# Two token-shift mixes move ahead of VectorE's reciprocal, and GpSimd's row stores move behind three low halves

## The chip, the cores and the metric

The kernel runs on one core of a Trainium2 chip. The metric is the device time of one execution in microseconds. A core has five engines with a queue each: TensorE (PE: matmuls), VectorE (DVE), ScalarE (ACT), GpSimd (POOL) and SyncE (SP, which issues DMAs). They run in parallel and wait for one another by semaphores.

## The reference, cut to what matters

Two layers on a sequence of 4096 tokens with 256 channels. The first is an RWKV block, the second a mixture of 8 experts beside a shared expert:

```python
x = x + layernorm(attn(layernorm(x)))      # attn: time mixing and channel mixing
x = x + layernorm(ffn(layernorm(x)))       # ffn: shared GEGLU + the argmax expert's GEGLU

# in attn, time mixing
xn = layer_norm(x, ln1_g, ln1_b);  xx = token_shift(xn)
xk = xn*mix_k + xx*(1-mix_k);  xv, xr alike
k, v = xk @ Wk.T, xv @ Wv.T;   sr = sigmoid(xr @ Wr.T)
rwkv = sr * wkv(time_decay, time_first, k, v)   # y = (e1*aa + e2*v) / (e1*bb + e2), scanned over tokens
x = x + rwkv @ Wo.T
# then channel mixing: relu(xk2 @ Wk_ffn.T)**2 @ Wv_ffn.T, gated by sigmoid(xr2 @ Wr_ffn.T)
```

## The kernel before

The sequence is cut into 16 chunks of 256 tokens. A step `i`, from -1 to 17, works on several chunks at once: time mixing of chunk `i` (`c0`), channel mixing of chunk `i-1` (`c1`), the shared expert and the routing of chunk `i-2` (`c2`), and the end of the shared expert and the storing of rows of chunk `i-3` (`c3`). It also normalizes and mixes the input of chunk `i+1`. Steps 6 to 13 are a hardware loop of an even and an odd step; the others are written out. After the steps a second stage takes 39 slots of routed rows through the experts. Each engine has its own `step` function, so the order of each engine's work is the order in which the calls stand there, written by hand.

Matmuls that need accuracy run as three fp16 products: a value is split into a high half (a ScalarE copy to fp16) and a low half (the difference, fp16). The names that matter here, with their lines:

- `halo` (L1002, DVE) copies the last column of the chunk before into `xnT`; it waits for both activations of `xnT_norm` (L663, ACT), which wait for PE's transposes.
- `delta_of` (L1506, POOL) is the difference of neighbouring columns of `xnT`; it waits for `halo`.
- `mix0` (L1008, DVE) makes `mixed[m]` = `delta` * a per-channel factor + `xnT`, two instructions for each of m = 0 (key), 1 (value), 2 (receptance). `mix_hi` (L785, ACT) and `mix_lo` (L1559, POOL) make its two halves, which PE's projections of the next step read.
- `gate` (L1150 to L1158, DVE) picks each token's expert: maxima and their indices, a cast (L1155) and a comparison.
- `den_r` (L1075), `num` (L1090), `divide` (L1080, a reciprocal) and `rw` (L1095, all DVE) end the `wkv` division. PE's `output` (L562) waits for `rw`. `den` and `now` are other names of `mixed[0]` and `mixed[1]`: `den_r` and `num` read them.
- `x3_gate`, `x3_sum` (L1113, L1118), `x2_sum` (L1102), three pairs of moments (L989, L992) and `shared` (L1203: `gu`) follow on DVE. PE's first projection of the next step waits for the third `shared` of a step.
- `sh_hi` (L778, ACT) and `sh_lo` (L1553, POOL) are the halves of `gu`.
- `scatter` (L1594, POOL) stores a chunk's rows by two indirect DMAs; `offsets` (L1498, POOL) and `x1_sum` (L1132, DVE) of the same step wait until they have landed, since they write the same buffer. `inverse1` (L1465 to L1475, POOL) stands behind `offsets`, and `ln2` (L669, ACT) waits for it; PE transposes what `ln2` writes, behind its key and value projections.
- `late_lo`, `early_lo` (L983, DVE) split expert weights; an odd step has two of them, an even step one.

Of the kernel before, what the change touches and what calls it, by code (L numbers as in the profile page):

```python
# [38 lines left out]
def wait(eng, sem, value):  # L39


    if not isinstance(value, int) or value > 0:
        eng.wait_ge(sem, value)


def build(nc, a):
    ctx = ExitStack()
    with ctx:
# [8 lines left out]
        def S(name):  # L57
            if name not in sems:
                sems[name] = ctx.enter_context(nc.semaphore(name))
            return sems[name]  # L60
# [572 lines left out]
        def _(act):  # L633
# [57 lines left out]
            def step(i, p, h):  # L691
# [68 lines left out]
                def sigmoid():  # L760
                    if on(c1):
                        wait(act, S("r2_mm"), c1 + 1)
                        wait(act, S("x1"), TT * c1)

                        act.activation(gate_r[:], yp[0][:], ACT.Tanh, scale=0.5 / WS).then_inc(S("sig"), 1)
# [8 lines left out]
                def sh_hi(g):  # L774
                    if on(c2):
                        wait(act, S("gu"), PAIRS * c2 + g + 1)
                        wait(act, S("sh_dn_mm"), c2)
                        act.activation(sh_s[:, 0, 2 * g:2 * g + 2, :], gu[g % GUS][:],  # L778
                                       ACT.Copy).then_inc(S("sh_hi"), 1)
# [69 lines left out]
                square(2)  # L849
                square(3)  # L850
                sigmoid()
                sh_hi(0)
                sh_hi(1)
                if at_step(i, NC + 1):
                    first_slot()
                late_hi()
                mix_hi(0)
                early_hi()
                mix_hi(1)
                own(2)  # L860
                gelu(2)
                mix_hi(2)
                if last:
                    sh_hi(2)
                gelu(3)
# [94 lines left out]
        def _(dve):  # L960
# [42 lines left out]

            def mix0(c, b, m):
                x = xnT[b]
                wait(dve, S("delta"), c + 1)
                for k in range(CT):
                    dve.scalar_tensor_tensor(out=mixed[m][:, k, :], in0=delta[:, k, :],  # L1008
                                             scalar=vec[:, MK + m, k:k + 1], in1=x[:, k, 0:CH],
                                             op0=ALU.mult, op1=ALU.add).then_inc(S("mix"), 1)  # L1010
# [185 lines left out]
            def step(i, p, h):  # L1196
# [75 lines left out]
                if on(c0):  # L1272
                    den_old(c0)
                    num_old(c0)
                    den_now(c0)
                own(0)
                if on(c2) and not at_step(i, NC + 1):
                    gate(c2)
# [1 line left out]
                    den_r(c0)  # L1280
                    num(c0)
                if on(i + 1):
                    halo(xnT, i + 1, 1 - p, "halo", "xnT")
                if on(c0):
                    divide(c0)
                late_lo(late_now(i, p, h))
                if on(i + 1):
                    mix0(i + 1, 1 - p, 0)
                if on(c0):
                    rw(c0)  # L1290
                if on(i + 1):
                    mix0(i + 1, 1 - p, 1)
                if on(c1):
                    x3_gate(c1)
                if on(i + 1):
                    carry(i + 1)
                if on(c1):
                    x3_sum(c1)
                if on(i + 1):
                    mix0(i + 1, 1 - p, 2)  # L1300
                own(1)
                if on(c0):
                    x2_sum(c0, p)
# [140 lines left out]
        def _(pool):  # L1444
# [84 lines left out]
            def step(i, p, h):  # L1529
# [83 lines left out]
                inverse0()  # L1613
                now_of()
                delta_of()
                scatter(c3, 1 - p)
                scatter_expert_input()
                sh_lo(0)
                mix_lo(0)
                mix_lo(1)  # L1620
                sh_lo(1)
                inverse2()
                offset2()
                inverse1()
                mix_lo(2)
                sh_lo(2)
                inverse3()
                sh_lo(3)
# [60 lines left out]
```

## Time and profile before

| | us |
|---|---|
| three runs | 1026.13, 1027.78, 1030.36 (median 1027.78) |
| the profiled execution | 1025.36 |
| its span, first to last instruction | 1023.5 |
| busy in the span: PE, DVE, ACT, POOL | 931.3, 743.4, 587.2, 577.4 |

The profile comes from one execution. Its span is the time from the first to the last instruction; the remaining 1.9 us of that execution lie around it. The chunk steps take the span up to about 690 us, the slots the rest. A matmul's recorded duration includes its passage through the array, so that back-to-back matmuls overlap in the record: 0.27 us each, one every 0.11 us.

### The profile page before, as it was taken

The page shows a single profiled execution, that of the slowest core. Times are in us where ns is not written, and L with a number is a line of the kernel's source. Part 1 is how long each engine was busy: PE and PEld are TensorE (multiplying, and loading weights), DVE is VectorE, ACT ScalarE, POOL GpSimd, SP SyncE. Part 2 cuts the span into 40 slices and gives each one's busy share as a digit, 9 for nine tenths or more (in the row PEclk, how much of TensorE's full clock was granted, in tenths as well). Part 3 has the DMA queues.
Part 4 walks back from the last instruction along what each step waited for, and adds up shares of the span by engine and source line. Part 5 has one row for each costly group of instructions (what it writes and reads, how often), then busy time and mean ns, then how long its engine had stood idle before and what let it go on. Part 6 is the DMA issues. An engine that isn't in the chain of part 4 may idle for free.

```text
span 1023.5 us, 28016 instructions
## 1 busy us (share of the span) xinstructions
PE 931.3 (91%) x9734; PEld 838.2 (82%) x9734; DVE 743.4 (73%) x1653; ACT 587.2 (57%) x1014; POOL 577.4 (56%) x800
## 2 busy tenths in 40 slices
PE   3387999999999999999999999779999999999994
PEld 2266888888888888888888888668999999999994
DVE  5989999999999999999999894523444444444442
ACT  4477768768768768768768756323333333333331
POOL 5445757755756756756757632443554555554553
PEclk9687999999999999999999999989999999999997
DMA  7113151251251251251252248466876788486510
GB/s 236 62 53 110 45 207 52 94 207 51 96 208 49 95 205 45 99 205 46 98 205 93 84 156 283 164 222 213 273 259 228 232 294 270 144 275 196 176 55 22
DMA packets 87338, 156.36 MB, mean 153 GB/s; under 512 B 5549, under 2 KB 68142, under 8 KB 82160
## 3 DMA queue, kind: packets, MB, share of 16 engines
q1 hardware_dynamic: 35760, 72.74, 20.8%
q10 hardware_dynamic: 46960, 65.89, 19.8%
q0 software_dynamic: 4560, 16.98, 4.3%
q8 instruction: 33, 0.54, 0.2%
q14 instruction: 25, 0.20, 0.1%
HBM read 178.35 MB, written 50.51 MB: 224 GB/s over the span
## 4 chain that ended last, share of the span: by engine, by line
PE 59%; DVE 25%; issue 8%; DMA 2%; POOL 2%; ACT 2%; SPq 1%; ACTq 1%; DVEq 0%; POOLq 0%
PE up L342 12%; PE up L344 11%; PE up L343 11%; DVE mixed L1008 6%; PE yp L342 6%; PE yp L344 6%; PE yp L343 6%; DVE stats L989 2%; DVE arena L983 2%; PE tp L351 2%; DVE er L1080 1%; DVE gu L1203 1%; PE yp L549 1%; PE yp L546 1%; DVE x L1102 1%
## 5 line engine op out<-in xcount | busy, mean ns | idle before, releaser
L342 PE MATMUL up<-mix_s,arena 128*128 128x128 f16 x1248 | 211.1, 219 | 1.6 <-DMA arena<-w_split 1.6
L343 PE MATMUL up<-mix_s,arena 128*128 128x128 f16 x1248 | 211.1, 219 | 0.0
L344 PE MATMUL up<-mix_s,arena 128*128 128x128 f16 x1248 | 211.1, 219 | 0.0
L342 PE MATMUL up<-xf_s,arena 128*128 128x256 f16 x512 | 140.3, 274 | 2.8 <-issue 1.7
L343 PE MATMUL up<-xf_s,arena 128*128 128x256 f16 x512 | 140.3, 274 | 0.0
L344 PE MATMUL up<-xf_s,arena 128*128 128x256 f16 x512 | 140.3, 274 | 0.0
L1654 POOL TENSOR_TENSOR kf_s<-ex,kf_s 128x512 f16<-128x512 f32 x78 | 90.1, 1156 | 85.2 <-ACT kf_s L942 85.1
L1425 DVE SCALAR_TENSOR_TENSOR ex<-up,ex 128x512 f32<-128x512 f32 x78 | 54.0, 692 | 101.9 <-ACT ex L936 101.4
L342 PEld LDWEIGHTS up<-mix_s,arena 128*128 128x128 f16 x1248 | 122.1, 98 | 2.0 <-DMA arena<-w_split 1.8
L343 PEld LDWEIGHTS up<-mix_s,arena 128*128 128x128 f16 x1248 | 122.1, 98 | 0.4
L344 PEld LDWEIGHTS up<-mix_s,arena 128*128 128x128 f16 x1248 | 122.1, 98 | 0.0
L936 ACT ACTIVATE ex<-up 128x512 f32<-128x512 f32 x78 | 45.9, 588 | 105.0 <-PE up L344 54.6
L942 ACT ACTIVATE kf_s<-ex 128x512 f16<-128x512 f32 x78 | 49.2, 630 | 80.1 <-DVE ex L1425 74.2
L1008 DVE SCALAR_TENSOR_TENSOR mixed<-delta,vec,xnT 128x256 f32<-128x256 f32 x96 | 93.6, 1016 | 1.2 <-POOL delta L1506 1.2
L1553 POOL TENSOR_TENSOR sh_s<-gu,sh_s 128x512 f16<-128x512 f32 x64 | 78.5, 1229 | 17.7 <-ACT sh_s L778 17.4
L1559 POOL TENSOR_TENSOR mix_s<-mixed,mix_s 128x512 f16<-128x512 f32 x48 | 64.6, 1346 | 42.2 <-ACT mix_s L785 42.2
L342 PE MATMUL yp<-arena,kf_s 128*128 128x256 f16 x312 | 85.1, 273 | 0.7 <-issue 0.7
L344 PE MATMUL yp<-arena,kf_s 128*128 128x256 f16 x312 | 85.0, 273 | 0.0
L343 PE MATMUL yp<-arena,kf_s 128*128 128x256 f16 x312 | 85.0, 273 | 0.0
L342 PE MATMUL yp<-arena,sh_s 128*128 128x256 f16 x256 | 71.6, 280 | 8.2 <-POOL sh_s L1553 8.2
L1506 POOL TENSOR_TENSOR delta<-xnT 128x512 f32<-128x512 f32 x16 | 16.6, 1039 | 102.9 <-DVE xnT L1002 102.9
L344 PE MATMUL yp<-arena,sh_s 128*128 128x256 f16 x256 | 71.6, 280 | 0.0
(228 smaller groups left out, 2902.2 us busy)
## 6 DMA issues: line engine op xcount, KB each, us to landing
arena<-w_split ACTq DMA_DIRECT2D x117, 1024.0 KB
arena<-in_W SPq DMA_DIRECT2D x24, 1024.0 KB, 6.3
w_split<-arena SPq DMA_DIRECT2D x24, 1024.0 KB, 8.9
rows<-routed_rows ACTq DMA_DIRECT2D x39, 261.0 KB, 2.9
routed_rows<-x_in SPq DMA_DIRECT2D x8, 650.0 KB, 6.4
normed<-routed_rows ACTq DMA_DIRECT2D x39, 128.0 KB, 2.6
x_in<-in_x SPq DMA_DIRECT2D x16, 256.0 KB, 2.8
x_res<-in_x SPq DMA_DIRECT2D x16, 256.0 KB, 2.7
```

The costliest lines, as they stand in the source:

```text
L342: pe.matmul(out, stat(0), mov(0), start=first, stop=False)
L343: pe.matmul(out, stat(0), mov(1), start=False, stop=False)
L344: return pe.matmul(out, stat(1), mov(0), start=False, stop=last)
L351: m = pe.transpose(bank[:, k, t * P:(t + 1) * P], src[:, t, k * P:(k + 1) * P], ident[:])
L936: act.activation(slot_g[q], up[2 * q][:].rearrange("p k n -> p (k n)"), ACT.Gelu, scale=1 / WS).then_inc(S("slot_gelu"), 1)
L942: act.activation(slot_h[b][:, 0, q * FT // 2:(q + 1) * FT // 2, :], slot_g[q].rearrange("p (f n) -> p f n", n=P), ACT.Copy).then_inc(S("sl ...
L983: dve.scalar_tensor_tensor(out=cut[m % 2][:, 1, :], in0=raw[m], scalar=WS, in1=cut[m % 2][:, 0, :], op0=ALU.mult, op1=ALU.subtract).then_i ...
L1008: dve.scalar_tensor_tensor(out=mixed[m][:, k, :], in0=delta[:, k, :], scalar=vec[:, MK + m, k:k + 1], in1=x[:, k, 0:CH], op0=ALU.mult, op1 ...
L1425: dve.scalar_tensor_tensor(out=slot_g[q], in0=up[2 * q + 1][:].rearrange("p k n -> p (k n)"), scalar=HS / WS, in1=slot_g[q], op0=ALU.mult, ...
L1553: pool.tensor_tensor(sh_s[:, 1, 2 * g:2 * g + 2, :], gu[g % GUS][:], sh_s[:, 0, 2 * g:2 * g + 2, :], ALU.subtract).then_inc(S("sh_lo"), 1)
L1559: pool.tensor_tensor(mix_s[m][:, 1], mixed[m][:], mix_s[m][:, 0], ALU.subtract).then_inc(S("mix_lo"), 1)
L1654: pool.tensor_tensor(hs[:, 1], slot_g[q].rearrange("p (f n) -> p f n", n=P), hs[:, 0], ALU.subtract).then_inc(S("slot_h_lo"), 1)
```

## The change

Three queues get another order; no arithmetic changes. On VectorE, `halo` moves up, to just behind `den_now` and ahead of `gate`. The key's and value's mixes move ahead of `divide`, with two waits that keep `den` and `now` from being overwritten early. The receptance's mix and the copy `carry` follow `rw`, ahead of `x3_gate`. On ScalarE the high halves are interleaved: `mix_hi(0)`, `sh_hi(0)`, `mix_hi(1)`, `sh_hi(1)`, and `mix_hi(2)` moves ahead of `gelu(2)`. On GpSimd, `mix_lo(0)`, `mix_lo(1)` and `sh_lo(0)` move ahead of `scatter`, and `mix_lo(2)` moves ahead of `inverse2`.

```diff
@@ ACT, in step
                 sigmoid()
+                mix_hi(0)
                 sh_hi(0)
+                mix_hi(1)
                 sh_hi(1)
                 if at_step(i, NC + 1):
                     first_slot()
                 late_hi()
-                mix_hi(0)
                 early_hi()
-                mix_hi(1)
+                mix_hi(2)
                 own(2)
                 gelu(2)
-                mix_hi(2)
@@ DVE
             def mix0(c, b, m):
                 x = xnT[b]
+                if m == 0:
+                    wait(dve, S("denominator"), 4 * c - 1)
+                if m == 1:
+                    wait(dve, S("num"), c)
                 wait(dve, S("delta"), c + 1)
@@ DVE, in step
                     den_now(c0)
+                if on(i + 1):
+                    halo(xnT, i + 1, 1 - p, "halo", "xnT")
                 own(0)
                 if on(c2) and not at_step(i, NC + 1):
                     gate(c2)
                 if on(c0):
                     den_r(c0)
                     num(c0)
                 if on(i + 1):
-                    halo(xnT, i + 1, 1 - p, "halo", "xnT")
+                    mix0(i + 1, 1 - p, 0)
+                    mix0(i + 1, 1 - p, 1)
                 if on(c0):
                     divide(c0)
                 late_lo(late_now(i, p, h))
-                if on(i + 1):
-                    mix0(i + 1, 1 - p, 0)
                 if on(c0):
                     rw(c0)
                 if on(i + 1):
-                    mix0(i + 1, 1 - p, 1)
+                    mix0(i + 1, 1 - p, 2)
+                    carry(i + 1)
                 if on(c1):
                     x3_gate(c1)
-                if on(i + 1):
-                    carry(i + 1)
-                if on(c1):
                     x3_sum(c1)
-                if on(i + 1):
-                    mix0(i + 1, 1 - p, 2)
@@ POOL, in step
                 delta_of()
-                scatter(c3, 1 - p)
                 scatter_expert_input()
-                sh_lo(0)
                 mix_lo(0)
                 mix_lo(1)
+                sh_lo(0)
+                scatter(c3, 1 - p)
                 sh_lo(1)
+                mix_lo(2)
                 inverse2()
                 offset2()
                 inverse1()
-                mix_lo(2)
                 sh_lo(2)
```

On VectorE, in the middle of a step, the rows stood as follows before (`mixed<-mixed,ex` is `den_now`, `xnT<-xnT` is `halo`, `best` to `onehot` are `gate`, `er<-er,mixed` is `den_r`, `val<-mixed,dist` is `num`, `mixed<-delta` are the mixes, `val<-val,er` is `rw`):

```order
L1070 TENSOR_TENSOR mixed<-mixed,ex 128x512
L1150 MAX best<-tp 128x8 x2
L1153 MAX_INDEX best_at<-best,tp 128x8 x2
L1155 CAST best_f<-best_at 128x2
L1158 TENSOR_SCALAR onehot<-iota_e,best_f 128x8 x2
L1075 SCALAR_TENSOR_TENSOR er<-er,mixed 128x512
L1090 TENSOR_TENSOR val<-mixed,dist 128x512
L1002 COPY xnT<-xnT 128x2
L1080 RECIPROCAL er<-er 128x512
L1008 SCALAR_TENSOR_TENSOR mixed<-delta,vec,xnT 128x256 x2
L1095 TENSOR_TENSOR val<-val,er 128x512
L1008 SCALAR_TENSOR_TENSOR mixed<-delta,vec,xnT 128x256 x2
```

The copy is now the first of them and four mixes stand ahead of the reciprocal. The same place in the changed kernel, whose lines here are four higher:

```order
L1074 TENSOR_TENSOR mixed<-mixed,ex 128x512
L1002 COPY xnT<-xnT 128x2
L1154 MAX best<-tp 128x8 x2
L1157 MAX_INDEX best_at<-best,tp 128x8 x2
L1159 CAST best_f<-best_at 128x2
L1162 TENSOR_SCALAR onehot<-iota_e,best_f 128x8 x2
L1079 SCALAR_TENSOR_TENSOR er<-er,mixed 128x512
L1094 TENSOR_TENSOR val<-mixed,dist 128x512
L1012 SCALAR_TENSOR_TENSOR mixed<-delta,vec,xnT 128x256 x4
L1084 RECIPROCAL er<-er 128x512
L1099 TENSOR_TENSOR val<-val,er 128x512
L1012 SCALAR_TENSOR_TENSOR mixed<-delta,vec,xnT 128x256 x2
```

So `rw` now follows the reciprocal at once, and everything from the first maximum on stands behind the copy. On GpSimd, in the same stretch, the rows were these before (`delta` is the difference, `routed_rows` the scatter, `sh_s` and `mix_s` the low halves, `inv<-mv` the start of an inverse):

```order
L1506 TENSOR_TENSOR delta<-xnT 128x512
L1594 DMA routed_rows<-rows,row_of 35840x780 x2
L1553 TENSOR_TENSOR sh_s<-gu,sh_s 128x512
L1559 TENSOR_TENSOR mix_s<-mixed,mix_s 128x512 x2
L1553 TENSOR_TENSOR sh_s<-gu,sh_s 128x512
L1465 TENSOR_TENSOR inv<-mv,eps_ws 128x2
```

And in the changed kernel, in the same place:

```order
L1507 TENSOR_TENSOR delta<-xnT 128x512
L1560 TENSOR_TENSOR mix_s<-mixed,mix_s 128x512 x2
L1554 TENSOR_TENSOR sh_s<-gu,sh_s 128x512
L1595 DMA routed_rows<-rows,row_of 35840x780 x2
L1554 TENSOR_TENSOR sh_s<-gu,sh_s 128x512
L1560 TENSOR_TENSOR mix_s<-mixed,mix_s 128x512
L1466 TENSOR_TENSOR inv<-mv,eps_ws 128x2
```

The two indirect DMAs moved behind three low halves, and the receptance's low half moved ahead of the inverses.

## Rows read from the trace of the kernel before

**Rows 1.** The chain of work that ended last: shares of the span by engine.

```profile
PE 59%; DVE 25%; issue 8%; DMA 2%; POOL 2%; ACT 2%; SPq 1%; ACTq 1%; DVEq 0%; POOLq 0%
```

**Rows 2.** Busy us by engine in steps 8 and 9, PEclk, DMA share, GB/s.

```profile
310.20:347.69 37.49, 36.99 (x311) 32.61 (x312) 35.40 (x80) 29.97 (x50) 26.13 (x36) 1.00 0.27 91
347.69:387.20 39.51, 37.22 (x311) 32.58 (x311) 37.43 (x81) 28.94 (x53) 26.20 (x36) 1.00 0.39 140
```

**Rows 3.** PE's waits from 103 to 566 us: total us, times, longest.

```profile
PE up L342 <- DVE gu L1203: 13.7, 12, 1.7
PE yp L562 <- DVE val L1095: 4.1, 6, 0.8
```

**Rows 4.** Timeline of DVE in step 8: start us, us, engine, line, instruction.

```profile
330.19 0.17 DVE L1150 MAX8 best<-tp 128x8 f32<-128x8 f32 x1
...
330.89 0.17 DVE L1155 CAST best_f<-best_at 128x2 f32<-128x2 uint32 x1
...
332.57 0.16 DVE L1002 COPY xnT<-xnT 128x2 f32<-128x2 f32 x1
332.64 3.35 DVE L1080 RECIPROCAL er<-er 128x512 f32<-128x512 f32 x1
335.90 2.17 DVE L1008 SCALAR_TENSOR_TENSOR mixed<-delta,vec,xnT 128x256 f32<-128x256 f32 x2
```

**Rows 5.** Timeline of POOL in step 8.

```profile
332.89 1.04 POOL L1506 TENSOR_TENSOR delta<-xnT 128x512 f32<-128x512 f32 x1 [5.53 <-DVE xnT L1002]
...
335.61 0.98 POOL L1594 DMA_INDIRECT routed_rows<-rows,row_of  x1 [0.30 <-issue]
336.60 1.17 POOL L1553 TENSOR_TENSOR sh_s<-gu,sh_s 128x512 f16<-128x512 f32 x1
338.93 1.16 POOL L1559 TENSOR_TENSOR mix_s<-mixed,mix_s 128x512 f16<-128x512 f32 x1 [1.15 <-ACT mix_s L785]
```

**Rows 6.** Timeline of ACT in step 8.

```profile
331.05 1.04 ACT L663 ACTIVATE xnT<-tp,vec 128x256 f32<-128x256 f32 x2
...
338.23 0.62 ACT L785 ACTIVATE mix_s<-mixed 128x512 f16<-128x512 f32 x1
```

**Rows 7.** Timeline of PE: the output projection in steps 8 and 9.

```profile
340.08 1.89 PE L562 MATMUL yp<-w_o,val 128*128 128x256 f32 x8
...
378.34 1.99 PE L562 MATMUL yp<-w_o,val 128*128 128x256 f32 x8 [0.66 <-DVE val L1095]
```

**Rows 8.** Timelines of ACT and DVE in step 9.

```profile
368.49 1.03 ACT L663 ACTIVATE xnT<-tp,vec 128x256 f32<-128x256 f32 x2
...
369.82 0.17 DVE L1150 MAX8 best<-tp 128x8 f32<-128x8 f32 x1
...
377.61 0.68 DVE L1095 TENSOR_TENSOR val<-val,er 128x512 f32<-128x512 f32 x1
```

**Rows 9.** Timeline of DVE: the first mix of step 8 by itself.

```profile
335.90 0.39 DVE L1008 SCALAR_TENSOR_TENSOR mixed<-delta,vec,xnT 128x256 f32<-128x256 f32 x1
```

**Rows 10.** Timeline of DVE in step 0, POOL idle during the two mixes.

```profile
38.05 0.78 DVE L1008 SCALAR_TENSOR_TENSOR mixed<-delta,vec,xnT 128x256 f32<-128x256 f32 x2
38.75 0.69 DVE L1095 TENSOR_TENSOR val<-val,er 128x512 f32<-128x512 f32 x1
```

**Rows 11.** Timelines of DVE and POOL near 619 us: a cast beside a difference.

```profile
619.08 1.08 DVE L1175 CAST row_of<-row_f 128x2 uint32<-128x2 f32 x1
...
618.98 1.15 POOL L1553 TENSOR_TENSOR sh_s<-gu,sh_s 128x512 f16<-128x512 f32 x1
```

**Rows 12.** Landing of the scatter's DMAs: in step 9, then over the whole trace.

```profile
DMA to landing us min/median/max: 6.3/6.5/6.7
...
DMA to landing us min/median/max: 3.0/6.1/10.5
```

**Rows 13.** Timelines of POOL and ACT at the end of step 9.

```profile
387.01 0.20 POOL L1465 TENSOR_TENSOR inv<-mv,eps_ws 128x2 f32<-128x2 f32 x1
...
388.81 1.09 ACT L669 ACTIVATE normed<-x,inv 128x256 f32<-128x256 f32 x2 [0.98 <-POOL inv L1475]
```

## The prediction

> **What bounds the kernel now.** I read the chain of waits first: PE has 59% of it and DVE 25% [rows 1]. So in the chunk steps these two hand the path to each other. Then I read two neighbouring steps of the loop, 8 and 9 [rows 2]. PE is busy for about 37 us in both, at full clock, but step 8 takes 37.49 us and step 9 takes 39.51. PE alone would need about 37.0 a step, so the odd step holds some 2.4 us of waits and the even one 0.5. The waits of PE say where they are: from step 2 to step 14 there are 13.7 us for DVE's `gu` at the end of a step (12 times, up to 1.7) and 4.1 us for `rw` ahead of the output projection (6 times, about 0.7) [rows 3]. Odd steps end with the 1.7, even ones with about 0.5; the `rw` wait belongs to odd steps, and in step 8 the output projection starts without one [rows 7]. Removing every one of these waits would bring 17.8 us. More than that PE cannot give back in these steps.
>
> DVE is late at a step's end because its mixes are long: the two key mixes of step 8 took 2.17 us together [rows 4], while the first alone took 0.39 [rows 9] and a pair beside an idle POOL 0.78, with the next instruction 0.70 after the pair's start [rows 10]. The long one meets POOL's `sh_lo`, 336.60 to 337.77, and ends with it; the short one ran beside an indirect DMA, 335.61 to 336.59 [rows 5]. So a mix is held by a POOL difference and not by the scatter. The reciprocal is not held: `delta` ran for 1.04 us inside its 3.35 [rows 4, 5].
>
> **What the change does, part by part.** I work on the clock of steps 8 and 9, counted from where PE is, because PE's order is the same and DVE meets PE in the middle of each step.
>
> *The copy.* `xnT` is complete at 331.05 + 1.04 = 332.09 in step 8 [rows 6]. DVE reached the place where the copy now stands at 330.19 [rows 4]. So in an even step DVE now waits 1.9 us there, with `gate`, `den_r`, `num`, the mixes, the reciprocal and `rw` queued behind. In step 9 `xnT` is there at 369.52 and DVE comes at 369.82 [rows 8]: no wait, because the odd step's second weight split makes DVE later.
>
> *Up to the mixes.* In step 8 `gate`, `den_r` and `num` took from 330.19 to the copy at 332.57, that is 2.38 us, and the instruction behind the copy started 0.07 after it [rows 4]. Even step: copy at 332.13, first maximum at 332.20, mixes at 334.58. Odd step: copy at 369.82, mixes at 372.27.
>
> *`delta` loses its cover.* It started 0.32 us after the copy and took 1.04 [rows 4, 5], beside the reciprocal. Now it runs beside `gate`, from 332.45 to 333.49. The cast comes 0.70 after the first maximum [rows 4], at 332.90. A cast that met a POOL difference took 1.08 instead of the 0.17 of [rows 4], and ended as the difference did [rows 11]. So this cast waits 0.59 us; the bounds are nothing and 0.59. I take 0.59, since the start of `delta` is set by the copy and comes first. The first mix then starts at T0 = 335.17 in the even step and 372.86 in the odd one.
>
> The Trainium skill ("SBUF — State Buffer", section "Who interferes with whom") says the same against the change: copies and casts may use the port pair that VectorE shares with GpSimd, and whoever issues first keeps it for the whole instruction. By that rule the sum is the one below, -7.0 us; were the cast free, each step would be 0.59 us shorter and the sum -14.1.
>
> *The four mixes.* POOL has nothing to do after `delta` until ScalarE's high half, so they run at 0.70 a pair [rows 10]: 1.40, against 2.17 for the first two before. The reciprocal follows, T0+1.40 to T0+4.75.
>
> *POOL beside the reciprocal.* The key's mixes end at T0+0.78. ScalarE started its high half 0.16 after they ended (338.07, 338.23) and took 0.62, and POOL followed 0.08 later [rows 4 to 6]: `mix_lo(0)` starts at T0+1.64. Three differences of 1.16 in a row, less 0.05 of overlap each, end at T0+5.05. `rw` reads two SBUF tensors as the mixes do. It wants to start at T0+4.75 and is held 0.3 us; bounds are nothing, and 1.16 if it met a whole difference. I take 0.3. It ends near T0+5.65, and PE started 0.05 after it in step 9 [rows 7, 8]: output projection at T0+5.70.
>
> *What PE then waits.* Even: 340.87 instead of 340.08, 0.79 us more; the 0.5 at the end goes. Odd: PE is free at 378.34 - 0.66 = 377.68 [rows 7] and starts at 378.56, a wait of 0.88 instead of 0.66.
>
> *Behind `rw`.* The receptance's mixes fall beside the scatter, where one took 0.39 [rows 9]; before they met two differences. `carry` may be held up to one indirect DMA (0.98 [rows 5]). DVE then waits for the output projection itself, sums and takes two pairs of moments, and `gu` is ready more than 1 us before PE wants it. That spare time is what hides `carry`, the later `inverse2` (POOL) and the reordered high halves (ScalarE, 30 of 37 us busy [rows 2]). So the 1.7 and the 0.5 at the steps' ends go whole. SP's queue is not passed: its loads and stores wait for `x1`, `normed` and the weight splits, none of which moves across it.
>
> *The sum.* Even step: +0.79 - 0.48 = +0.31. Odd step: -1.70 + 0.22 = -1.48. A pair: -1.17. Mixes for a next chunk stand in the odd steps 3 to 13 and the even steps 4 to 14, six pairs: -7.0 us. Steps 0 to 2 are filling steps; I count them at nothing, within 1.5 us of it either way (a pair is worth 1.2). Steps 15 to 17 have no mixes, and the slots are untouched. The profiled execution took 1025.36 (span 1023.5), so 1018.4; the median of the runs shown is 2.4 higher, and on that basis the forecast is **1020.8 us**.
>
> **The rivals.** *Nothing is held* (0.18): cast and `rw` run free. Then `rw` ends at 340.01 in the even step, and PE waits nothing; odd 0.07. A pair gives -0.48 - 1.70 - 0.59 = -2.77, six -16.6: 1011. For it: the two holds are worked out to a few tenths, and small shifts could undo them. Against it: the cast of [rows 11].
>
> *`rw` meets a whole difference* (0.17): 0.86 more in every step, a pair +0.55, six +3.3: 1031, and 1026 when it is half of that. For it: three differences in a row leave POOL no pause, and ScalarE need only be 0.3 us late. It cancels the gain from 0.6 us more per step on.
>
> *The later scatter* (0.16; the rival on the slower side). `offsets` waits for the landing, and `inverse1` and `ln2` stand behind it. In the odd step the first DMA is issued near 378.2, the second at 379.6. From `inverse1`'s start to `ln2`'s end it took 2.9 us (387.01 to 389.90 [rows 13]); PE wants the result behind the key and value projections, about 388.1. So a landing later than 5.6 us after issue costs PE what lies beyond. Step 9 showed 6.3 to 6.7 while weights were moving, the trace up to 10.5 [rows 12]. At 6.5: 0.9 a pair, 1026. It turns the change slower from 6.8 us on, by over 0.5% from 7.6, and 10.5 would give about 1050. Against it: 3.0 is seen too, and the scatter's new place is at the end of the weight traffic. I give half of this to a result within 0.5% and half to slower.
>
> *It changes nothing* (0.04): DVE's order does not set PE's waits. Against it stand the waits in [rows 3].
>
> **How the numbers follow.** A measurement of this kernel can tell about 0.5% (5.1 us) from no change. The forecast has 0.45, with its own range 1016 to 1025; of it nearly all is beyond 5.1 us, some is not. Faster: 0.44 + 0.18 = 0.62. Same: the rest of the forecast, `rw` 0.15, scatter 0.08, nothing 0.04, together 0.28. Slower: scatter 0.08 and the far end of `rw` 0.02, 0.10. The range 1011 to 1028 leaves out the far ends of `rw` and of the scatter.
>
> **What would show it.** In the changed profile: (1) DVE idle about 1.9 us ahead of the copy L1002 in even steps, for ScalarE's `xnT`, none in odd ones; (2) the cast L1159 near 0.76 us; (3) the key's and value's mixes near 0.39 each; (4) low halves of 1.16 inside the reciprocal, `rw` 0.3 longer; (5) PE's waits for `gu` gone, for `val` about 0.8 in every step; (6) no wait of POOL or DVE for a landing; steps of 37.8 and 37.9 us. I am wrong if PE waits for `normed2`'s transposes, if `rw` takes over 1.3 us, or if `gu` still ends last.

## The result, and the profile after

The changed kernel takes 1023.39 us in the median of six runs (1021.9 to 1025.26); six runs of the kernel before gave 1029.99. The ratio is 0.9952, interval 0.9933 to 0.9971: about 5 us faster, and the interval excludes no change. (The two medians alone lie 6.6 us apart, but the kernel before had medians from 1026.1 to 1030.0 in its four sets of runs, so the ratio with its interval is the better figure.) A later measurement of the same kernel gave 0.9963 (0.9949 to 0.9978). The forecast was 1020.8 in a range of 1011 to 1028. The time is in the range; the sum behind it is not what happened, as the stages show.

Two neighbouring steps of the changed kernel, from reciprocal to reciprocal, with busy us by engine (PE, weight loads, DVE, ACT, POOL), PEclk, DMA share and GB/s. [rows 2] cut elsewhere in a step, so only the sum of a pair compares:

```profile
335.00:372.68 37.68, 37.14 (x314) 32.85 (x313) 35.40 (x82) 30.29 (x52) 26.35 (x35) 1.00 0.28 98
372.68:410.17 37.49, 36.71 (x311) 32.45 (x310) 33.38 (x81) 28.60 (x51) 26.33 (x35) 1.00 0.39 139
```

A pair is 75.2 us instead of 77.0. Cut where [rows 2] are, at the key's projection, the even step takes 37.49 us as before and the odd one 37.67 instead of 39.51. What PE waits for from 105 to 575 us has one line left, against the two of [rows 3]:

```profile
PE yp L562 <- DVE val L1099: 11.0, 13, 3.3
```

The waits for `gu` are gone; those for `rw` are in every step now, and one of them is 3.3 long. The middle of step 8 on VectorE, to be read beside [rows 4] (the wait before an instruction and its releaser stand in brackets):

```profile
330.51 0.17 DVE L1002 COPY xnT<-xnT 128x2 f32<-128x2 f32 x1 [1.86 <-ACT xnT L663]
...
331.29 0.61 DVE L1159 CAST best_f<-best_at 128x2 f32<-128x2 uint32 x1
...
333.42 1.67 DVE L1012 SCALAR_TENSOR_TENSOR mixed<-delta,vec,xnT 128x256 f32<-128x256 f32 x4
335.00 3.35 DVE L1084 RECIPROCAL er<-er 128x512 f32<-128x512 f32 x1
338.38 0.74 DVE L1099 TENSOR_TENSOR val<-val,er 128x512 f32<-128x512 f32 x1
339.04 0.87 DVE L1012 SCALAR_TENSOR_TENSOR mixed<-delta,vec,xnT 128x256 f32<-128x256 f32 x2
```

On GpSimd in the same stretch, beside [rows 5]:

```profile
330.84 1.04 POOL L1507 TENSOR_TENSOR delta<-xnT 128x512 f32<-128x512 f32 x1 [4.09 <-DVE xnT L1002]
335.03 2.28 POOL L1560 TENSOR_TENSOR mix_s<-mixed,mix_s 128x512 f16<-128x512 f32 x2 [3.15 <-ACT mix_s L785]
337.27 1.16 POOL L1554 TENSOR_TENSOR sh_s<-gu,sh_s 128x512 f16<-128x512 f32 x1
...
338.74 1.31 POOL L1595 DMA_INDIRECT routed_rows<-rows,row_of  x1 [0.16 <-issue]
```

The three low halves fill the reciprocal and end 0.08 us behind it (338.43 and 338.35); `rw` and the receptance's mixes then run beside the first indirect DMA and keep nearly their free length. PE's output projection in steps 8 and 9, beside [rows 7]:

```profile
339.17 1.99 PE L562 MATMUL yp<-w_o,val 128*128 128x256 f32 x8 [0.54 <-DVE val L1099]
376.84 0.91 PE L562 MATMUL yp<-w_o,val 128*128 128x256 f32 x3 [0.78 <-DVE val L1099]
```

Landing of the stores (us, least, median, most) in steps 8 and 9, and from 105 to 575 us, beside [rows 12]:

```profile
DMA to landing us min/median/max: 3.2/3.7/4.4
...
DMA to landing us min/median/max: 3.0/3.5/4.6
```

**Where the time came from and went.** I cut each trace at three places that all kernels have: the output projection of step 3, that of step 15, and the issue of the first slot's weights (L901 in most). The slots follow. Worked out from those three rows of each trace, in us, with the measured ratio:

| kernel | start to step 3 | steps 3 to 15 | step 15 to slots | slots | ratio to before |
|---|---|---|---|---|---|
| before | 147.6 | 460.5 | 65.3 | 350.1 | 1 |
| changed | 151.4 | 449.3 | 69.5 | 353.3 | 0.9952 (0.9933 to 0.9971) |
| changed, again | 151.2 | 449.3 | 69.5 | 350.4 | 0.9963 (0.9949 to 0.9978) |
| e1_fill | 147.7 | 449.3 | 69.8 | 351.3 | 0.9933 (0.9913 to 0.9954) |
| e2_tail | 153.3 | 449.3 | 67.0 | 353.9 | 0.9967 (0.9954 to 0.998) |
| e3_halo | 151.9 | 448.6 | 69.4 | 351.1 | 0.9947 (0.9928 to 0.9965) |
| e4_dve | 155.5 | 477.1 | 68.2 | 352.7 | 1.0273 (1.025 to 1.0297) |
| e6_first | 153.4 | 460.3 | 65.0 | 352.3 | 1.0042 (1.0021 to 1.0063) |
| e7_act | 152.1 | 497.6 | 69.4 | 350.5 | 1.0459 (1.0434 to 1.0483) |
| e9_pool | 152.6 | 453.8 | 65.3 | 350.2 | 0.9977 (0.9958 to 0.9995) |
| e10_space | 149.2 | 450.6 | 65.3 | 350.1 | 0.9948 (0.9932 to 0.9964) |
| e8_best | 148.2 | 445.6 | 66.3 | 350.9 | 0.9869 (0.9846 to 0.9891) |

The change wins 11.2 us in the twelve steps from 3 to 15, and loses 3.8 while the pipeline fills and 4.1 while it drains. The four executions whose order is the same in steps 3 to 15 (changed, changed again, e1_fill, e2_tail) agree there to 0.03 us. The slots, which no kernel here touches, took 350.1 to 353.9 without any order in it (the changed kernel itself 353.3 and 350.4). The start varies by 2 us between kernels that are alike up to there (151.4 and 153.3), with a granted clock of 0.90 and 0.83 from 60 to 100 us. Differences of 3 us and less are therefore read from the stages, not from totals.

The loss at the start, in step 2 (before, DVE and POOL):

```profile
103.52 3.35 DVE L1080 RECIPROCAL er<-er 128x512 f32<-128x512 f32 x1
106.78 0.78 DVE L1008 SCALAR_TENSOR_TENSOR mixed<-delta,vec,xnT 128x256 f32<-128x256 f32 x2
107.48 0.68 DVE L1095 TENSOR_TENSOR val<-val,er 128x512 f32<-128x512 f32 x1
...
104.78 1.16 POOL L1553 TENSOR_TENSOR sh_s<-gu,sh_s 128x512 f16<-128x512 f32 x1
```

and after (DVE, then POOL and PE):

```profile
100.42 0.17 DVE L1002 COPY xnT<-xnT 128x2 f32<-128x2 f32 x1 [1.60 <-ACT xnT L663]
...
107.00 3.34 DVE L1084 RECIPROCAL er<-er 128x512 f32<-128x512 f32 x1
110.38 1.70 DVE L1099 TENSOR_TENSOR val<-val,er 128x512 f32<-128x512 f32 x1
...
109.27 2.27 POOL L1554 TENSOR_TENSOR sh_s<-gu,sh_s 128x512 f16<-128x512 f32 x2
...
112.13 3.39 PE L562 MATMUL yp<-w_o,val 128*128 128x256 f32 x8 [3.33 <-DVE val L1099]
```

Before, `rw` ended at 108.16 and PE came to the projection at 108.77; now `rw` ends 3.9 us later, and PE waits 3.3. Two things make up the 3.9. First, the reciprocal starts 3.5 us later, because the copy waits 1.6 for ScalarE, the gate is held a little, and four mixes stand ahead. In the steady steps the change pays for this by freeing the mixes from the low halves; the key's two, ahead of `rw`, took 2.17 us there [rows 4]. In step 2 nothing ahead of `rw` was held: with no store ahead of it, the shared expert's low half ran inside the reciprocal (104.78), and the two mixes took 0.78. That they no longer stand between the reciprocal and `rw` gives back only 0.6. Second, no store separates the low halves now, so a fourth one follows the third and `rw` meets it whole: 1.70 instead of 0.68, which is 1.0 of the 3.9. In e10_space, where `rw` is free (0.69), PE still waits 2.3 at this place. Behind the wait the granted clock is 0.83 from 110 to 120 us, where it was 1.00 before, and the eight matmuls take 3.39 us instead of 1.89: part of them ran at 1.2 GHz and not at 2.4.

The loss at the end, in step 16 (POOL, then DVE):

```profile
633.24 1.16 POOL L1554 TENSOR_TENSOR sh_s<-gu,sh_s 128x512 f16<-128x512 f32 x1 [18.99 <-ACT sh_s L778]
634.57 1.04 POOL L1595 DMA_INDIRECT routed_rows<-rows,row_of  x1 [0.17 <-issue]
635.91 2.74 POOL L1595 DMA_INDIRECT routed_rows<-rows,row_of  x1 [0.30 <-issue]
...
643.51 1.78 DVE L1136 SCALAR_TENSOR_TENSOR rows<-gate_r,inv,x_res 128x256 f32<-128x256 f32 x2 [1.47 <-DMA routed_rows<-rows,row_of]
```

There the store stands behind a low half that waits 19 us for ScalarE, and `x1_sum` waits for its landing. That is part of the loss; e2_tail below separates it.

### The profile page after: what moved, and what is told of

Read it like the earlier page. It is cut to its first block, busy times and chain, and to the rows that moved or that the text cites. A ratio compares the mean times of both kernels' runs of the same rounds, so it can differ in the third digit from the quotient of the medians.

```text
span 1023.5 us, 28050 instructions
## 1 busy us (share of the span) xinstructions
PE 932.7 (91%) x9734; PEld 839.7 (82%) x9734; DVE 719.4 (70%) x1653; ACT 587.0 (57%) x1014; POOL 587.9 (57%) x800
## 4 chain that ended last, share of the span: by engine, by line
PE 60%; DVE 17%; issue 8%; ACTq 6%; ACT 4%; POOL 2%; DMA 2%; DVEq 0%; POOLq 0%
PE up L342 12%; PE up L344 12%; PE up L343 12%; PE yp L342 6%; PE yp L343 6%; PE yp L344 6%; DVE er L1084 5%; PE yp L562 3%; ACTq L881 2%; DVE mixed L1012 2%; PE tp L351 1%; DVE arena L983 1%; DVE val L1099 1%; ACTq L901 1%; ACTq L884 1%
## 5 line engine op out<-in xcount | busy, mean ns | idle before, releaser
L1560 POOL TENSOR_TENSOR mix_s<-mixed,mix_s 128x512 f16<-128x512 f32 x48 | 57.9, 1222 | 55.7 <-ACT mix_s L785 55.7
L342 PE MATMUL yp<-arena,sh_s 128*128 128x256 f16 x256 | 72.8, 284 | 10.4 <-POOL sh_s L1554 10.4
L771 ACT ACTIVATE gu<-up 128x512 f32<-128x512 f32 x64 | 36.8, 596 | 69.8 <-PE up L344 60.2
L343 PE MATMUL yp<-arena,sh_s 128*128 128x256 f16 x256 | 72.8, 284 | 0.0
L344 PE MATMUL yp<-arena,sh_s 128*128 128x256 f16 x256 | 72.5, 283 | 0.0
```

The source lines that it names most:

```text
L342: pe.matmul(out, stat(0), mov(0), start=first, stop=False)
L343: pe.matmul(out, stat(0), mov(1), start=False, stop=False)
L344: return pe.matmul(out, stat(1), mov(0), start=False, stop=last)
L771: act.activation(gu[g % GUS][:], up[(3 + 2 * g) % 4][:], ACT.Gelu, scale=1 / WS).then_inc(S("gelu"), 1)
L1560: pool.tensor_tensor(mix_s[m][:, 1], mixed[m][:], mix_s[m][:, 0], ALU.subtract).then_inc(S("mix_lo"), 1)
```

## The experiments

**e1_fill, the old order while the pipeline fills.** On DVE, and alike on ACT and POOL:

```diff
+                if isinstance(i, int) and i <= 2:
+                    own(0)
...
+                else:
+                    if on(i + 1):
+                        halo(xnT, i + 1, 1 - p, "halo", "xnT")
...
```

> Steps up to 2 have the order of before on VectorE, ScalarE and GpSimd; from step 3 on the changed order stands. Theory: the change costs 3.5 us while the pipeline fills (the first projection of step 3 starts at 122.7 us of the span in the changed kernel, 119.3 before), because in step 2 the reciprocal stands behind the mixes and the product rw behind a low half of the shared expert; with the old order there the start of step 3 comes back to about 119.3 and the whole gets 3.4 us shorter than the changed kernel: about 1021.5 where before stands at 1030.0, a ratio of 0.992. Rival: the lost time is given back by waits of the later steps anyway (another engine sets the rhythm there), so that the start of step 3 is early and the result stays at the changed kernel's 0.995. A second rival: the seam between the two orders at step 3 costs a wait of 1 to 2 us, ratio 0.9935.

Its output projection of step 3, which stands at 151.37 in the changed kernel:

```profile
147.74 0.48 PE L562 MATMUL yp<-w_o,val 128*128 128x256 f32 x1 [0.66 <-DVE val L1106]
```

The 3.6 us come back and stay: theory borne out. The 449.3 behind it in both leave no room for a seam's cost. The ratio, 0.9933, is a little above the 0.992 expected and by itself cannot be told from the changed kernel's.

**e2_tail, the stores early from step 15 on.**

```diff
+                early_store = isinstance(i, int) and i >= NC - 1
+                if early_store:
+                    scatter(c3, 1 - p)
                 mix_lo(0)
                 mix_lo(1)
                 sh_lo(0)
-                scatter(c3, 1 - p)
+                if not early_store:
+                    scatter(c3, 1 - p)
```

> The changed kernel, but from step 15 on the two indirect DMAs of the row stores stand ahead of the low halves again, as before. Theory: the change loses about 3 us in step 16, where the stores now stand behind a low half that waits 19 us for ScalarE, and VectorE's sum for the first layer's end waits for their landing; with the stores early the first slot's weights are issued 3 us earlier (about 667 instead of 670 us) and the whole is 3 us shorter: ratio to before 0.992. Rival: the sum's wait is only where the lost time shows, and what follows (the store of the rows, the zeros, the gathers) is bound elsewhere: ratio 0.995, the first slot's weights at 670 as in the changed kernel.

The last stage is 67.0 instead of 69.5; the stores are issued from 630.45 us on instead of 634.57, and the sum no longer waits for a landing:

```profile
643.65 1.81 DVE L1136 SCALAR_TENSOR_TENSOR rows<-gate_r,inv,x_res 128x256 f32<-128x256 f32 x2 [0.53 <-POOL inv L1471]
```

Its start was 1.9 us late by chance, and its total (0.9967) cannot be told from the changed kernel's. So 2.5 of the 4.1 us are the late store. With the stores early in all steps (e6_first, e9_pool, e10_space) the stage is 65.0 to 65.3, as before the change. Of these e6_first has e2_tail's order on every engine from step 15 on, so the other 1.6 are not the order of these steps. The two traces part in one place. In both PE waits 2.39 us for `normed` at the start of step 16 and then starts the same matmuls of the shared expert. Their first run takes 2.61 us in e6_first and 4.29 in e2_tail, where the granted clock is 0.83 from 610 to 620 us; in e6_first it is 1.00 from 613 to 633. PE then works on without a wait for another 27 us, 1.6 late all the while. The changed kernel shows the same 0.83 from 610 to 620. So here TensorE's clock accounts for the 1.6. Why it fell in some executions and not in others is not shown: e8_best, too, has this order and this wait, and kept 1.00 there (603 to 613 us).

**e3_halo, the copy behind the gate.**

```diff
-                if on(i + 1):
-                    halo(xnT, i + 1, 1 - p, "halo", "xnT")
                 own(0)
                 if on(c2) and not at_step(i, NC + 1):
                     gate(c2)
+                if on(i + 1):
+                    halo(xnT, i + 1, 1 - p, "halo", "xnT")
```

> The changed kernel, but on VectorE the copy of the halo column stands behind the routing choice (gate), just ahead of the denominator's product, instead of ahead of the gate. Theory: the even steps' 1.9 us of waiting for ScalarE's xnT ahead of the copy goes, since the gate's 1.5 us lie beside it; the reciprocal starts 0.9 to 1.2 us earlier there, TensorE's wait for rw (0.64 in each step) falls to about 0 in even steps, which is 0.6 times six or seven: 4 us off, ratio to before 0.991. Rival: the difference delta then runs beside the denominator's product and the numerator, which read two SBUF tensors each, and holds them or is held by them; the mixes wait for delta, the start of the reciprocal moves by 0.3 us at most and the ratio stays at 0.995. If both are held in odd steps too, it is slower by up to 0.6 in every step: ratio 1.000.

An even step, and then the odd one (DVE, POOL, PE):

```profile
330.94 0.17 DVE L1002 COPY xnT<-xnT 128x2 f32<-128x2 f32 x1 [0.67 <-ACT xnT L663]
...
331.72 1.53 DVE L1094 TENSOR_TENSOR val<-mixed,dist 128x512 f32<-128x512 f32 x1
...
369.78 0.68 DVE L1094 TENSOR_TENSOR val<-mixed,dist 128x512 f32<-128x512 f32 x1
371.48 1.67 DVE L1012 SCALAR_TENSOR_TENSOR mixed<-delta,vec,xnT 128x256 f32<-128x256 f32 x4 [1.01 <-POOL delta L1507]
...
369.44 1.93 POOL L1507 TENSOR_TENSOR delta<-xnT 128x512 f32<-128x512 f32 x1 [5.67 <-DVE xnT L1002]
...
377.23 0.48 PE L562 MATMUL yp<-w_o,val 128*128 128x256 f32 x1 [1.44 <-DVE val L1099]
```

The theory held for even steps: PE waits nothing there. In odd steps the rival held: `delta` started inside `den_r` (369.18 to 369.87), was held through `num` as well, took 1.93 instead of 1.04, and the mixes waited for it. In even steps `delta` went ahead of `num`, and `num` took 1.53 instead of 0.68. Why `num` went first in the one and not in the other, though it was recorded behind the start of `delta` in both, is not shown. Odd steps pay with 1.44 instead of 0.78, and a pair stays at 75.1. The copy belongs behind the gate in even steps and ahead of it in odd ones.

**e4_dve, VectorE's part alone.** ScalarE and GpSimd keep the order of before:

```diff
@@ ACT, in step
-                mix_hi(0)
                 sh_hi(0)
-                mix_hi(1)
                 sh_hi(1)
...
                 late_hi()
+                mix_hi(0)
                 early_hi()
-                mix_hi(2)
+                mix_hi(1)
...
+                mix_hi(2)
@@ POOL, in step
+                scatter(c3, 1 - p)
+                sh_lo(0)
                 mix_lo(0)
                 mix_lo(1)
-                sh_lo(0)
-                scatter(c3, 1 - p)
...
-                mix_lo(2)
...
+                mix_lo(2)
```

> VectorE's part of the change alone: its order is the changed one, ScalarE and GpSimd have the order of before (stores of rows ahead of the low halves; the shared expert's first low half directly behind them). Theory: what pays is that the mixes are no longer held by low halves; here the shared expert's low half runs near the mixes and the high halves of the mixes come later, so that a low half meets rw or the receptance's mixes: mixes over 0.39 us each, TensorE's wait for rw above 0.64 a step, and the gain in steps 3 to 14 is at most half of the 10.7 us of the changed kernel; the tail's 3 us are not lost. Together between 1025 and 1030 where before stands at 1030, ratio 0.996 to 1.000. Rival: VectorE's order alone ends the waits for gu; GpSimd and ScalarE follow from it, the steps are 37.6 us as in the changed kernel and, with the stores early, the ratio is 0.992.

It is far slower than either expected: 477.1 us in steps 3 to 15. An odd step (DVE, POOL, PE):

```profile
389.78 4.29 DVE L1012 SCALAR_TENSOR_TENSOR mixed<-delta,vec,xnT 128x256 f32<-128x256 f32 x4
...
391.12 1.17 POOL L1554 TENSOR_TENSOR sh_s<-gu,sh_s 128x512 f16<-128x512 f32 x1
392.23 1.16 POOL L1560 TENSOR_TENSOR mix_s<-mixed,mix_s 128x512 f16<-128x512 f32 x1
...
398.27 0.70 PE L562 MATMUL yp<-w_o,val 128*128 128x256 f32 x2 [3.54 <-DVE val L1099]
```

The mixes meet two low halves and take 4.29 us instead of 1.67; since they now stand ahead of the reciprocal, PE pays for it. The theory named the mechanism and had its size wrong. The 27.8 us above the changed kernel are not the order's price alone. PE's busy time in these steps is 451.0 us instead of 442.3, at a mean granted clock of 0.98 instead of 1.00: behind some of the longer waits the same matmuls ran at 1.2 GHz.

**e6_first, the stores first in all steps**, beside the changed kernel once more (e5_again, in the table).

```diff
+                scatter(c3, 1 - p)
                 mix_lo(0)
                 mix_lo(1)
                 sh_lo(0)
-                scatter(c3, 1 - p)
                 sh_lo(1)
```

> The changed kernel once more, beside the three others of this group on one chip. Every theory expects the ratio of its first measurement, 0.995 with its interval 0.993 to 0.997, and a pair of steps of 75.2 us; it is there so that the others can be compared with it directly.

> The changed kernel with the two indirect DMAs of the row stores ahead of the three low halves again, in all steps. Theory: indirect DMAs hold no mix, so the place of the stores is worth nothing in steps 3 to 14 (a pair stays at 75.2 us, rw's wait at about 0.55 and 0.8) and the tail gets its 3 us back: the first slot's weights are issued about 72 us behind the last reciprocal instead of 74.4, and the ratio is 0.992. What made VectorE's order alone slow (81 us a pair) is then the low half of the shared expert standing ahead of those of the mixes. Rival: the stores, issued over some 2.6 us beside the cast and the four mixes, hold them by half a microsecond or more a step; a pair is over 76 us and the ratio 0.998 or more. A second rival: the stores push the first low half back by 0.5 us, and the third then meets rw whole: 0.9 us more a step, a pair of 77.

A step of it (DVE, then POOL):

```profile
339.46 1.66 DVE L1012 SCALAR_TENSOR_TENSOR mixed<-delta,vec,xnT 128x256 f32<-128x256 f32 x4
...
344.42 1.71 DVE L1099 TENSOR_TENSOR val<-val,er 128x512 f32<-128x512 f32 x1
...
339.58 1.21 POOL L1595 DMA_INDIRECT routed_rows<-rows,row_of  x1 [0.30 <-issue]
341.08 2.27 POOL L1560 TENSOR_TENSOR mix_s<-mixed,mix_s 128x512 f16<-128x512 f32 x2 [0.29 <-ACT mix_s L785]
343.31 2.27 POOL L1554 TENSOR_TENSOR sh_s<-gu,sh_s 128x512 f16<-128x512 f32 x2
```

The theory fell, but not to the first rival: the mixes beside an indirect DMA keep 1.66. The second rival has the price, though not by its road: it is not the third low half that `rw` meets but a fourth. Without the stores between them, the shared expert's second low half follows the first, and `rw` meets it whole (1.71). A pair is 77.2, and steps 3 to 15 gain nothing against before. In the changed kernel the late stores are what keeps that low half away from `rw`.

**e7_act, ScalarE's part undone** (the ACT part of e4's diff, nothing else).

> The changed kernel with ScalarE's order of before (the high halves of the mixes behind those of the shared expert and the weight's). Theory: ScalarE's order matters little: it has 8 us of idle time in a step, the key's high half comes at most one activation (0.6 us) later, and GpSimd's three low halves end as much later, which rw meets: TensorE's waits for rw grow by up to 0.6 a step, a pair is 75.2 to 76.4 us, ratio 0.995 to 1.002. Rival: ScalarE's order carries the change: GpSimd's low halves, now first in its queue, wait for the high halves behind a weight's activation, the three fall on rw and on the receptance's mixes, and a pair is above 78 us as with VectorE's order alone: ratio above 1.01.

ScalarE and GpSimd in a step, then DVE and PE:

```profile
355.73 1.91 ACT L655 ACTIVATE arena<-arena 128x2048 f16<-128x2048 f32 x1
...
358.23 1.16 POOL L1560 TENSOR_TENSOR mix_s<-mixed,mix_s 128x512 f16<-128x512 f32 x1 [5.43 <-ACT mix_s L785]
...
369.47 0.88 DVE L1136 SCALAR_TENSOR_TENSOR rows<-gate_r,inv,x_res 128x256 f32<-128x256 f32 x2 [2.50 <-POOL inv L1471]
...
372.50 0.55 PE L351 MATMUL tp<-ident,normed 128*128 128x128 f32 x3 [2.60 <-ACT normed L669]
```

ScalarE turns to a weight's half before the mixes' halves, so GpSimd's first low half starts 3.9 us behind the first mix (354.33) instead of 1.6. Everything behind it on GpSimd moves back, and at the step's end PE waits for `normed` (28.0 us in 10 waits). The rival was right that ScalarE's order is needed, by another road than it named: `rw` is not held here, the inverses are late. Here too the clock adds to the price: PE is busy 457.3 us in steps 3 to 15 instead of 442.3, at 0.97 instead of 1.00.

**e9_pool, GpSimd's part undone** (the POOL part of e4's diff, nothing else).

> The changed kernel with GpSimd's order of before alone (stores first, the shared expert's first low half ahead of the mixes' two, the receptance's low half behind the inverses); VectorE and ScalarE as changed. It separates the two things that VectorE's order alone left undone (81 us a pair). Theory: the loss there came from GpSimd's order: the shared expert's low half starts beside the four mixes (they took 2.80 us instead of 1.67) and the two low halves behind it run into rw or the receptance's mixes (2.68 instead of 0.87); with ScalarE's new order this stays, a pair is 78 to 81 us, ratio 1.010 to 1.027. Rival: it came from ScalarE's late high halves (without its part the pair was 84): with ScalarE's order the low halves are in time, the mixes lose 1.1 us a step at most, a pair is 76 to 77.5 and the ratio 0.999 to 1.008.

```profile
341.24 1.11 DVE L1099 TENSOR_TENSOR val<-val,er 128x512 f32<-128x512 f32 x1
...
341.76 1.61 POOL L1554 TENSOR_TENSOR sh_s<-gu,sh_s 128x512 f16<-128x512 f32 x1
```

The rival is right on the pair, 76.0 us (453.8 for steps 3 to 15); the ratio, 0.9977, lies just below its range. What is held is not the four mixes, as it had it, but `rw` (1.11) and the receptance's mixes. From e4_dve, ScalarE's part is worth 23.3 us there (477.1 to 453.8), of which 8.7 are PE's busy time at the lower clock, and GpSimd's the last 4.5 (453.8 to 449.3). No run leaves VectorE's part out, so what the other two orders would do without it is not shown.

**e10_space, stores first and three low halves in a row.**

```diff
+                scatter(c3, 1 - p)
                 mix_lo(0)
                 mix_lo(1)
                 sh_lo(0)
-                scatter(c3, 1 - p)
-                sh_lo(1)
                 mix_lo(2)
+                sh_lo(1)
```

> The kernel with the stores first in all steps (77.2 us a pair), but the receptance's low half ahead of the shared expert's second one, so that GpSimd has three low halves behind one another instead of four, then waits for ScalarE. Theory: what cost 1 us a step there was the fourth low half, which rw met whole (1.71 us instead of 0.74); the stores' place itself costs nothing: rw is back at about 0.75, a pair at 75.2, TensorE's waits for rw at 0.5 and 0.8, and since the stores are early the tail keeps its 2.7 us: ratio about 0.993. Rival: the stores beside cast and mixes push the third low half back so far that rw meets it: a pair stays at 76 or more, ratio 0.998 or more. A second rival: the second low half of the shared expert, now behind the receptance's, holds gelu's buffer or the sums on VectorE, and the wait for gu comes back at the step's end: pair 75.5 to 76.5.

```profile
336.19 0.69 DVE L1099 TENSOR_TENSOR val<-val,er 128x512 f32<-128x512 f32 x1
...
335.08 1.15 POOL L1554 TENSOR_TENSOR sh_s<-gu,sh_s 128x512 f16<-128x512 f32 x1
338.52 1.56 POOL L1560 TENSOR_TENSOR mix_s<-mixed,mix_s 128x512 f16<-128x512 f32 x1 [2.29 <-ACT mix_s L785]
```

GpSimd now waits for ScalarE where the fourth low half stood, `rw` is free, and a pair is 75.1. The exchange of two low halves is all that parts it from e6_first, so that the fourth low half was e6's cost is shown. The start and the tail are better too (149.2, 65.3). Its profiled execution, 1016.95, is the shortest of eleven; the median is 1022.0, so the total bears out less than the trace.

**e8_best**, the edits of e1 and e2 with the copy by parity:

```diff
-                if on(i + 1):
+                if p == 1 and on(i + 1):
                     halo(xnT, i + 1, 1 - p, "halo", "xnT")
                 own(0)
                 if on(c2) and not at_step(i, NC + 1):
                     gate(c2)
+                if p == 0 and on(i + 1):
+                    halo(xnT, i + 1, 1 - p, "halo", "xnT")
```

> Three edits together: the order of before up to step 2; the stores of rows early from step 15 on; and on VectorE the halo copy ahead of the routing choice in odd steps (as in the changed kernel) and behind it in even ones. Theory: the gains lie in different stretches and add up: start of step 3 back by 3.4 us, the tail by 2.7, and in each even step TensorE's wait for rw of 0.54 goes while the odd one keeps 0.78, six times: 3.2. In all 9.3 us less than the changed kernel: ratio about 0.986 if the changed kernel stands at 0.995. Rival: VectorE is the bound over a pair of steps (68.8 of 75.2 us busy and its own waits behind TensorE), so that what the even step wins the odd one waits for, as with the copy behind the choice in all steps (0 and 1.44 in place of 0.54 and 0.78): a pair stays at 75.2, and only the start and the tail come through, 6 us, ratio 0.989.

The output projection in an even and an odd step:

```profile
334.09 1.13 PE L562 MATMUL yp<-w_o,val 128*128 128x256 f32 x4
...
371.77 0.48 PE L562 MATMUL yp<-w_o,val 128*128 128x256 f32 x1 [0.79 <-DVE val L1106]
```

The even step waits nothing and the odd one no longer than in the changed kernel; a pair is 74.5. The three gains add up: 1013.77 us against 1027.33, a ratio of 0.9869. This version beats both kernels.

## Why the prediction came out, point by point

*The copy's wait* (1.9 us in even steps, none in odd ones): 1.86 and none in step 9. As forecast.

*The cast*: it came 0.70 behind the first maximum, as forecast, and `delta` 0.33 behind the copy. It was held 0.44 and not 0.59: it took 0.61 where it takes 0.17 alone [rows 4], and ended with `delta`. The forecast let it wait for `delta` and only then run its own 0.17, though in [rows 11] the cast ends with the difference. The Trainium skill ("SBUF — State Buffer", section "Who interferes with whom") says that a cast can use the port pair that VectorE shares with GpSimd, and that whoever issues first keeps it. This trace agrees for the cast. e3 shows the other order with a product in place of the cast: there `delta` started inside `den_r` and was stretched, to 1.43 in the even step and 1.93 in the odd one.

*The four mixes*: not held, 1.58 to the reciprocal instead of 1.40. *The low halves*: T0+1.61 to T0+5.01, forecast 1.64 to 5.05. `rw` was held 0.06 instead of 0.3, and PE started at T0+5.75, forecast 5.70.

*PE's waits*: 0.54 and 0.78 against 0.79 and 0.88. With the 0.48 and 1.65 for `gu` and the 0.66 for `rw` [rows 7] gone, the named waits give 1.47 a pair; I forecast 1.17 and measured 1.83 in steps 8 and 9. The rest lies in PE's recorded busy time (74.2 to 73.9 a pair), mostly in two places. The value's projection takes 0.26 less. And the last matmul ahead of a wait is recorded with its whole 0.27 us, where otherwise the next starts after 0.11: two such waits for `gu` are gone, and one for `rw` has come. Over six pairs this term was 11.2 and not 7.0: right in mechanism, sized too small. By step, the forecast was 37.8 and 37.9 (its own sum gives 38.0 for the odd one), and 37.49 and 37.67 came. The measured pair lies between the forecast and the rival "nothing is held" (2.77): the cast was held, `rw` hardly.

*"Steps 0 to 2 ... I count them at nothing, within 1.5 us"*: this step failed. They lost 3.8. About 1.0 came by the rival "`rw` meets a whole difference", which I had priced for the steady steps only; there are no stores in these steps, and I had not asked what takes their place on GpSimd. The larger part is that the copy's wait and the four mixes ahead of the reciprocal cost what they cost in any even step, while no hold ahead of `rw` was there to be removed: the key's mixes took 0.78 before, and not 2.17.

*"Steps 15 to 17 have no mixes, and the slots are untouched"*: true of the slots, but the steps lost 4.1. For 2.5 of it I looked for mixes and forgot that the store is moved there too, behind a low half that waits 19 us. Here the later-scatter rival came in, with a wait for the landing of 1.47. The other 1.6 go with the lower clock at the start of step 16, which no term of the forecast had.

*The later scatter in the loop*: no wait for a landing in steps 3 to 14. In step 9 the stores landed in 3.9 to 4.4 us instead of the 6.3 to 6.7 of [rows 12], and all of the loop's in 4.6 at most, below the 5.6 at which it would have cost anything. The argument that the weight traffic is nearly over by then fits: the DMA engines were busy for 0.65 to 0.72 of the time from 376 to 380 us, when these stores were issued and moved; before, it was 0.99 or more from 374 to 380.

*ScalarE's order counted at nothing*: the forecast leaned on it. Undone, it costs steps 3 to 15 48.3 us (e7), 15.0 of them PE's busy time at the lower clock, and I had not said so.

In sum the chunk steps gave 3.3 us (11.2 less 3.8 and 4.1) where 7.0 were forecast; the runs gave about 4 to 5. That the time came out 2.6 us from the forecast, and inside the range, is in part luck: one term was too small, two losses were missing, and the errors have opposite signs.

## What to carry to other kernels

When an order is changed in a pipelined loop, read the filling and the draining steps by themselves: the hold that the new order removes may not exist there while its costs do, an instruction that serves as a spacer in the steady steps may be missing, and one that was moved may stand behind a long wait. Look at the granted clock of each stage before a difference is put down to the order. An edit on three engines should be priced with each engine's part left out, since a part that seems to cost nothing can be what the others need. And where even and odd steps differ in load, the best place of an instruction can differ too.

## What the runs showed of the hardware that was not expected

A GpSimd instruction on 128x2, 0.20 us alone, was recorded with 2.32 where it met VectorE's split of a weight (e7_act, POOL and DVE):

```profile
380.61 2.32 POOL L1490 TENSOR_TENSOR inv<-inv 128x2 f32<-128x2 f32 x1
...
380.59 2.28 DVE L983 SCALAR_TENSOR_TENSOR arena<-arena 128x2048 f16<-128x2048 f32 x1
```

It waited out the whole split. Indirect DMAs, by contrast, held no mix (four mixes take 1.66 us beside one in e6_first, e9_pool and e10_space, and 1.67 without in the changed kernel). The Trainium skill (the same section) says that a VectorE instruction with two SBUF inputs contends with a GpSimd instruction that reads SBUF, and not with one that only writes it. The low halves behaved as the first and the indirect DMAs as the second; what the instruction of an indirect DMA reads and writes is not shown here.

The same wait of PE, 2.39 us for `normed` at the start of step 16, was followed by a stretch at 1.2 GHz in some executions (changed, e2_tail) and by none in others (e6_first, e8_best). In e2_tail the stretch cost 1.6 us.
